# Attention stages of a two-layer decoder: earlier copies on ScalarE, SyncE's maxima rows, and rotary weights without TensorE

**Profile.** One profiled execution on the slowest core, in us unless ns is written; L12 is line 12 of the kernel. 1 busy time (PEld: TensorE's weight loads), 2 busy tenths in 40 slices (PEclk: granted clock), 3 DMA queues, 4 the chain that ended last, 5 costly groups with the idle time before them and its releaser, 6 DMA issues. The chain is left out here.

```text
span 1649.1 us, 44211 instructions
## 1 busy us (share of the span) xinstructions
PE 1381.9 (84%) x15744; PEld 1100.1 (67%) x15744; DVE 1138.1 (69%) x4095; ACT 798.6 (48%) x1969; POOL 743.5 (45%) x1085
## 2 busy tenths in 40 slices
PE   1688888847999997968999999999854787866998
PEld 0466666735666665946778777778643666656998
DVE  5567766478888754658887878877545666656777
ACT  1355554634555543415565556565432665543332
POOL 3776774145444311136666666666436444230000
PEclk9899999867999997979999999999975999967999
DMA  4423331036555410010000000000005444200000
GB/s 124 124 79 89 100 89 36 2 114 180 153 159 166 147 39 1 1 39 2 2 1 2 2 2 2 2 1 2 2 7 137 131 128 129 60 1 4 17 16 16
DMA packets 79768, 95.17 MB, mean 58 GB/s; under 512 B 11281, under 2 KB 70993, under 8 KB 74200
## 3 DMA queue, kind: packets, MB, share of 16 engines
q1 hardware_dynamic: 72488, 90.13, 18.9%
q10 hardware_dynamic: 7088, 2.51, 0.6%
HBM read 70.10 MB, written 21.00 MB: 55 GB/s over the span
## 5 line engine op out<-in xcount | busy, mean ns | idle before, releaser
L1233 POOL TENSOR_TENSOR rot_qk<-rot_turns 128x512 f32<-128x512 f32 x128 | 163.8, 1280 | 160.9 <-DVE rot_turns L1354 157.9
L602 ACT ACTIVATE cross_expT<-cross_scoreB 128x512 f32<-128x512 f32 x256 | 151.5, 600 | 131.6 <-PE cross_scoreB L792 117.9
L723 DVE CUSTOM_DVE_ANT_0 self_seen<-self_scoreA,v_causal 128x128 bf16<-128x128 f32 x512 | 113.5, 281 | 79.4 <-PE self_scoreA L792 79.4
L1271 ACT COPY rot_pT<-rot_turn 128x512 f32<-128x512 f32 x128 | 81.8, 639 | 161.5 <-PE rot_out L1432 156.3
L1224 POOL TENSOR_TENSOR rot_probs<-rot_probs,rot_inv 128x512 f32<-128x512 f32 x128 | 132.9, 1040 | 24.7 <-DVE rot_inv L1317 22.5
L1251 ACT ACTIVATE rot_probs<-rot_score,rot_negmax 128x128 f32<-128x128 f32 x512 | 142.1, 435 | 0.0
L723 DVE CUSTOM_DVE_ANT_0 cross_seen<-cross_scoreA,cross_mask_q 128x128 bf16<-128x128 f32 x512 | 117.4, 286 | 34.6 <-PE cross_scoreA L792 34.6
L716 DVE TENSOR_REDUCE cross_negmax<-cross_scoreA 128x4 f32<-128x512 f32 x128 | 87.5, 688 | 73.1 <-PE cross_scoreA L792 71.3
L1354 DVE TENSOR_TENSOR rot_turns<-rot_proj,v_rope_cos 128x512 f32<-128x512 f32 x128 | 87.8, 686 | 56.0 <-PE rot_proj L1007 55.9
L792 PE MATMUL cross_scoreA<-cross_ks,cross_qs 125*128 125x128 bf16 x1024 | 104.5, 228 | 21.3 <-DMA cross_ks<-mask_scratch 8.3
L505 POOL TENSOR_SCALAR_AFFINE_SELECT self_expT<-self_expT 128x512 f32<-128x512 f32 x128 | 80.4, 634 | 70.9 <-ACT self_expT L602 70.0
(11 more groups left out here) (306 smaller groups left out, 4007.5 us busy)
## 6 DMA issues: line engine op xcount, KB each, us to landing
stack_scratch<-cross_part SPq DMA_DIRECT2D x32, 384.0 KB, 2.6
cross_qs<-stack_scratch SPq DMA_DIRECT2D x64, 192.0 KB
cross_ks<-stack_scratch SPq DMA_DIRECT2D x64, 192.0 KB
stack_scratch<-self_part SPq DMA_DIRECT2D x16, 384.0 KB
self_qs<-stack_scratch SPq DMA_DIRECT2D x32, 192.0 KB
self_ks<-stack_scratch SPq DMA_DIRECT2D x32, 192.0 KB
v_w_up<-in_L_ffn_up_weights SPq DMA_DIRECT2D x9, 512.0 KB, 6.7
v_w_down<-in_L_ffn_down_weights SPq DMA_DIRECT2D x9, 512.0 KB, 7.5
```

The source lines that it names most:

```text
L602: act.activation(expT[:, j % 4, :], scoreB[j % 2][:], ACT.Exp).then_inc(exp_done, 1)
L723: dve.tensor_tensor_reduce(seen[:, (8 * k + u) % 3, i, :], scoreA[u % 2][:, i * S:(i + 1) * S], hidden, -1.0, 3e38, ALU.add, ALU.min, to[: ...
L1233: pool.tensor_tensor(qk[:, n % 2, u % 2, u // 2], turns[:, i % 2, 0], turns[:, i % 2, 1, ::-1, :], ALU.add).then_inc(rotated, 1)
L1271: act.copy(pT[:, un % 2, :], turnb[:]).then_inc(pT_ready, 1)
```

**Timings so far.**

| | before |
|---|---|
| time, median of 3 runs | 1645.86 us (1645.46 to 1646.17) |
| the profiled execution: its time, its span | 1650.84 us, 1649.1 us |
| mean granted TensorE clock | 0.932 |
| TensorE busy (matmul) | 1381.9 us, 84% |
| VectorE busy | 1138.1 us, 69% |
| ScalarE busy | 798.6 us, 48% |
| GpSimd busy | 743.5 us, 45% |
| first and last exponential, self | 63.1 and 296.7 us |
| first exponential of cross 0, last of cross 1 | 387.1 and 1451.8 us |

**Reference program.**

```python
# layer 0, self-attention and cross-attention: 16 heads of 8 features
scores = q @ k.T + mask            # self: causal; cross 0: a mask per batch and query; cross 1: a mask per batch
attn = softmax(scores)             # needs the row maximum of every query
o = attn @ v                       # per head, then an output projection or the residual
# layer 1, self-attention ("rotary"): 16 heads of 64 features
q = x @ wq.T + bq; k = x @ wk.T + bk; v = x @ wv.T + bv
q, k = rope(q, k)
```

**Change tried.**

- ScalarE's copies of the output bank (`copy_out`), and cross 0's second copy of the turned output, stand ahead of the exponential of their slot instead of behind it.
- In self-attention SyncE issues the DMAs of the maxima rows; ScalarE issued them. SyncE's loop is ordered anew for that: in a step the queries' stack, maxima rows of the second sequence, keys' stack, parts, maxima rows of the first.
- In cross 0 the last row of each rotary matrix is loaded to all 128 partitions, GpSimd subtracts it in SBUF, a DMA then writes the bias row over the last row, and ScalarE and VectorE split the result from SBUF. TensorE's matmuls for this, and their PSUM bank's use, go. The loads start one step later.

```diff
@@ scalar
+                    if u == 0 and masked and has(t - 6):
+                        copy_onT(t - 6, 1)
+                    if u == 3 and has(t - 5):
+                        copy_out(t - 5, 1)
                     if u == 5 and masked and has(t - 5):
                         copy_onT(t - 5, 0)
+                    if u == 7 and has(t - 4):
+                        copy_out(t - 4, 0)
                     if has(e):
                         i = 8 * e + j
                         act.wait_ge(b_ready, i + 1)
                         if i >= 4:
                             act.wait_ge(pv_done, i - 3)
                         act.activation(expT[:, j % 4, :], scoreB[j % 2][:], ACT.Exp).then_inc(exp_done, 1)
-                    if u == 0 and masked and has(t - 6):
-                        copy_onT(t - 6, 1)
...
-                    if u == 3 and has(t - 5):
-                        copy_out(t - 5, 1)
...
-                    if u == 7 and has(t - 4):
-                        copy_out(t - 4, 0)
@@ scalar, copy_turned_max
-                act.wait_ge(front_emptied, filled(f"max{b}", n))
-                act.dma_start(qs[MAXROW:MAXROW + 3, n % LANES, :, b * S:(b + 1) * S], mT[:, n % 2, b, :]).then_inc(
-                    m_rows[b][n % 2], 16)
+                if not own:
+                    act.wait_ge(front_emptied, filled(f"max{b}", n))
+                    act.dma_start(qs[MAXROW:MAXROW + 3, n % LANES, :, b * S:(b + 1) * S], mT[:, n % 2, b, :]).then_inc(
+                        m_rows[b][n % 2], 16)
@@ sync
             for t in range(STEPS):
+                if has(t - 2):
+                    lane_free(t - 2)
+                    stack_queries(t - 2, (t - 2) % LANES)
+                if own and has(t - 4):
+                    max_rows(t - 4, 1)
+                if has(t - 2):
+                    stack_keys(t - 2, (t - 2) % LANES)
+                if has(t - 1):
+                    write_parts(t - 1)
...
+                if own and has(t - 3):
+                    max_rows(t - 3, 0)
...
-                    if t == NP:
+                    if t == NP + 1:
                         for side in ("up", "down"):
                             sp.wait_ge(stage_chain[side], STAGE * 9)
                         for i, name in enumerate(LATE):
                             sp.dma_start(whole_weights(v, i), a[name]).then_inc(late_loaded[i], 16)
                             for half in range(2):
+                                sp.dma_start(last_spread(v, i, half), a[name][P - 1:P, half * 512:(half + 1) * 512].to_broadcast(
+                                    [P, 512])).then_inc(late_loaded[i], 16)
+                    for i, name in enumerate(LATE):
+                        if t == NP + 2 + (i + 1) // 2:
+                            sp.wait_ge(less_done, 2 * i + 2)
+                            sp.dma_start(whole_weights(v, i)[P - 1:P], a["L1_attn_b" + name[1]]).then_inc(bias_loaded[i], 16)
@@ gpsimd
+                    if masked and (t - NP, u) in less_at:
+                        i, half = less_at[t - NP, u]
+                        pool.wait_ge(late_loaded[i], 16 * 3)
+                        pool.tensor_tensor(half_of(i, half), half_of(i, half), last_spread(v, i, half), ALU.subtract).then_inc(less_done, 1)
@@ tensor
-                        pe.matmul(lateb[:], v["less_last"][:], whole_weights(v, i)[:, at], start=True, stop=False)
-                        pe.matmul(lateb[:], v["last_row"][:], bias_half(v, i, half), start=False, stop=True).then_inc(less_done, 1)
```

More of the change, by code:

```diff
@@ L356, in narrow_attention @@
             lateb = bank("lateb")
-            down_turned, up_high, less_done, highs, lows = (sem("down_turned"), sem("up_high"), sem("less_done"),
-                                                            sem("highs"), sem("lows"))
-            late_part = lambda t: (LATE[(t - NP - 1) // 2], (t - NP - 1) % 2) if 0 <= t - NP - 1 < 2 * len(LATE) else None
+            down_turned, up_high, less_done, highs = (sem("down_turned"), sem("up_high"), sem("less_done"),
+                                                            sem("highs"))
+            less_at = {(2, 1): (0, 0), (2, 3): (0, 1), (2, 5): (1, 0), (2, 7): (1, 1), (3, 1): (2, 0), (3, 3): (2, 1)}
+            split_at = {(3, 4): (0, 0), (3, 6): (0, 1), (4, 1): (1, 0), (4, 3): (1, 1), (4, 4): (2, 0), (4, 6): (2, 1)}
+            bias_loaded = several("bias_loaded", len(LATE))
+            half_of = lambda i, half: whole_weights(v, i)[:, half * 512:(half + 1) * 512]
             of_part = lambda name, low, half: v[name][:, low, 4 * half:4 * half + 4, :].rearrange("p j e -> p (j e)")
@@ L413, in set_rows, with max_rows, write_parts, lane_free @@
                     sp.dma_start(qs[56:59, r], ones).then_inc(ones_rows[r], 16)
-            for t in range(STEPS):
[L416 to L432, removed]
+            def max_rows(n, b):
+                sp.wait_ge(front_emptied, filled(f"max{b}", n))
+                sp.dma_start(qs[MAXROW:MAXROW + 3, n % LANES, :, b * S:(b + 1) * S], mT[:, n % 2, b, :]).then_inc(
+                    m_rows[b][n % 2], 16)
+            def write_parts(n):
+                sp.wait_ge(part3, n + 1)
+                if has(n - 2):
+                    sp.wait_ge(stacked[(n - 2) % LANES], STACKED * ((n - 2) // LANES + 1))
+                sp.dma_start(scratch[n % 2].rearrange("s c d h t -> (d h) (s c) t"),
+                             part[:, n % 2].rearrange("p s c t -> p (s c) t")).then_inc(scr_written[n % 2], 16)
+            def lane_free(n):
+                if n < LANES:
+                    set_rows(n)
+                sp.wait_ge(scr_written[n % 2], 16 * (n // 2 + 1))
+                if has(n - LANES):
+                    sp.wait_ge(b_ready, 8 * (n - LANES + 1))
+            for t in range(STEPS):
+                if has(t - 2):
[7 more added lines that the diff above has]
+                    write_parts(t - 1)
                 if cross and t and has(t + 1):
@@ L457, in _ @@
                             for half in range(2):
-                                sp.dma_start(bias_half(v, i, half), a["L1_attn_b" + name[1]][:, half * 512:(half + 1) * 512]
-                                             ).then_inc(late_loaded[i], 16)
+                                sp.dma_start(last_spread(v, i, half), a[name][P - 1:P, half * 512:(half + 1) * 512].to_broadcast(
[4 more added lines that the diff above has]
+                            sp.dma_start(whole_weights(v, i)[P - 1:P], a["L1_attn_b" + name[1]]).then_inc(bias_loaded[i], 16)
         @block.gpsimd
@@ L640, in _ @@
                         act.copy(v["W_down"][:].rearrange("p j d -> p (j d)"), lateb[:]).then_inc(highs, 1)
[L641 to L644, removed]
+                    if masked and (t - NP, u) in split_at:
+                        i, half = split_at[t - NP, u]
+                        act.wait_ge(less_done, 2 * i + half + 1)
+                        act.wait_ge(bias_loaded[i], 16)
+                        act.activation(of_part(LATE[i], 0, half), half_of(i, half), ACT.Copy, scale=late_scale[LATE[i]]).then_inc(highs, 1)
                     n = t - 2
@@ L751, in _ @@
                         dve.tensor_tensor(v["W_up"][:, 1, :], v["up_odd"][:], v["W_up"][:, 0, :].bitcast(F32), ALU.subtract)
[L752 to L756, removed]
+                    if masked and (t - NP, u - 1) in split_at:
+                        i, half = split_at[t - NP, u - 1]
+                        dve.wait_ge(highs, 2 * i + half + 2)
+                        dve.scalar_tensor_tensor(of_part(LATE[i], 1, half), half_of(i, half), late_scale[LATE[i]],
+                                                 of_part(LATE[i], 0, half).bitcast(F32), ALU.mult, ALU.subtract)
                     if masked and u in (0, 2, 4, 7) and 0 <= operation(t, u) < 54:
@@ L1018, in whole_weights, with last_spread @@
     return v["w_up"][:, i, :] if i < 2 else v["w_down"][:, 0, :]
[L1021 to L1024, removed]
+def last_spread(v, i, half):
+    return [v["w_down"][:, 1, half * FH:(half + 1) * FH], v["products"][:, half, :],
+            v["down_even" if half else "up_even"][:]][i]
 def butterfly_operation(eng, v, side, k, part, loaded, chain, other):
```

**Estimate beforehand.** TensorE, working in order, was taken to carry the attention stages, stopped by a few waits. Gains of 13 + 12 + 3 + 6 + 6 = 40 us, less a little for overlap, gave 1608 us, range 1592 to 1630 us.

**Effect.** The edit saved 1.7% of the run time.

The changed kernel took 1617.66 us (median of four runs, 1614.44 to 1623.44), the kernel before 1645.68 us beside it: a ratio of 0.9833, 95% interval 0.9802 to 0.9864, 28.0 us less. Measured once more later, it was 1624.21 us (1617.94 to 1626.90) against 1647.03 us, a ratio of 0.9864 (0.9843 to 0.9886), 22.8 us less. It is faster, by between 1.1% and 2.0% as the two intervals have it. The changed kernel's runs go with TensorE's mean granted clock: 1614.44 us at 0.938, 1615.39 at 0.936, 1619.94 at 0.935, 1623.44 at 0.933.

A forecast was written before the change was run, and what follows sets the result against it.

The forecast's parts named there:

- 13 in self: Self-attention: 13 us back of TensorE's 20.2 us wait for ScalarE's copy of the output bank, once that copy precedes the exponential.
- 3 + 6 + 6 in cross 0: Cross 0: 3 us from the copies, 6 from four rotary halves in the full stream, 6 from the last two beside the drain.
- 12 in cross 1: Cross 1: 12 us back, most of the 29.8 us that TensorE waited for the copy in the two cross-attentions.
- the main mechanism: Attention stages: the copy waits behind an exponential that waits for later matmuls; moving it ahead shortens TensorE's wait, adding none.
- lies off the path: Self-attention: SyncE sending the maxima rows frees ScalarE but was counted as no gain.
- The slower end that the prediction feared: Self-attention: keys held behind maxima rows in SyncE's queue land late, 3 us in each of 16 steps, about 1655 us.
- The drain's term: Cross 0 after attention: last two rotary halves, about 4 us each in series, now lie beside the drain; 6 us gained.
- The term for the four halves inside the full stream: Cross 0: four rotary halves leave TensorE's full stream, 8.8 us of matmuls, of which 6 us were counted.
- The copies, forecast at 3 us: Cross 0: copies of the output bank ahead of the exponential give 3 us, held down by waits for the maxima rows' transfer.
- that limit: Cross-attentions: the maxima rows' transfer holds gains down; in cross 0 the score product after the copy waited 0.59 us for it.

**Why the prediction was right, and where it missed.**

The forecast was 1608 us in a range of 1592 to 1630, by a sum of 40 us: 13 in self, 3 + 6 + 6 in cross 0 and 12 in cross 1. The kernel took 1617.66 us, 28.0 less than before. The direction and the main mechanism held. The main cause of the gain is that ScalarE's copies of the output bank no longer stand behind an exponential: moving them alone took 17.4 us off (1647.77 to 1630.38 us), and the whole change lowered TensorE's wait for them from 20.2 to 1.4 us in self and from 29.8 to 13.8 us in the cross-attentions. The second cause is the rotary weights: alone they took 13.5 us off. The two together, without the third part (SyncE sending self's maxima rows), took 27.3 us off, less than their sum of 30.9.

Stage by stage, for all kernels measured, those with the same work in a stage in one column (us, one profile each; in self "both" is copies and SyncE's rows, in cross 0 copies and rotary weights):

| | as before | copies ahead | SyncE's rows or rotary alone | both |
|---|---|---|---|---|
| self: projection begins at | 308.1, 304.5 | 298.1, 296.2 | 301.4 (rows) | 292.9, 293.7, 294.6 |
| cross 0 takes | 306.9, 303.8 | 303.6 | 295.4 (rotary) | 292.9, 292.8, 293.8 |
| cross 1 takes | 235.9, 237.7, 236.7 | 227.3, 229.6, 226.6, 230.5 | | |

**Self, forecast 13 us.** The table gives 12.6 (means of 306.3 and 293.7). The size was right, its cause only in part, and so the size was partly luck: it was forecast for the copies, which alone gave about 9 us (306.3 to 297.2). The prediction said that letting SyncE send the maxima rows frees ScalarE but lies off the path. That step failed: sent by SyncE alone they took 6.2 us off the kernel, and with only the copies moved TensorE still waited 10.4 us for the copy. ScalarE had to issue the transfer of the first maxima, 0.73 us each, just ahead of that copy. The issue does not count as busy, so it isn't in ScalarE's share of the time. With copies and rows both moved, other waits of TensorE in self stood behind the old one:

```profile
PE self_frontb L882 <- POOL self_mpart L521: 6.1, 14, 1.1
PE self_outb L858 <- DVE self_inv L708: 5.4, 16, 0.8
...
PE self_outb L858 <- ACT self_raw L593: 1.4, 3, 0.5
```

The first was 2.0 us before, and 5.0 us with only the copies moved; the second was not on the list in either. Together they take back 9.5 of the 18.8 us that the copy gave. The slower end that the prediction feared, keys landing late behind the rows in SyncE's queue, did not come: TensorE waited for the keys once in self, 8.2 us in place of 7.3. Whether the rows are worth anything in the whole kernel on top of the rest stays open: with them it took 28.0 and 22.8 us off on two occasions, without them 27.3 on another, though self itself ended about 2 to 3 us earlier with them.

**Cross 0, forecast 3 + 6 + 6 us.** 305.4 to 293.2 us by the table's means, 12.2 in place of 15. The drain's term, 6 us for the last two halves, was sized a little low. VectorE's timeline in the drain of the kernel before, from the last moments of x to the start of the next norm (start, duration, [idle before]):

```profile
630.51 0.30 DVE L700 BATCH_NORM_AGGREGATE v_moments<-cross_stats 128x2 f32<-128x6 f32 x2
633.19 0.69 DVE L755 SCALAR_TENSOR_TENSOR v_wvT<-cross_lateb,v_wvT 128x512 fp32r<-128x512 f32 x1 [2.38 <-ACT v_wvT L644]
637.79 0.69 DVE L755 SCALAR_TENSOR_TENSOR v_wvT<-cross_lateb,v_wvT 128x512 fp32r<-128x512 f32 x1 [3.91 <-ACT v_wvT L644]
639.69 0.18 DVE L89 TENSOR_SCALAR v_vareps<-v_moments 128x32 f32<-128x32 f32 x1 [1.21 <-PEq L48]
```

and in the changed kernel:

```profile
608.60 0.30 DVE L728 BATCH_NORM_AGGREGATE v_moments<-cross_stats 128x2 f32<-128x6 f32 x2
610.11 0.18 DVE L89 TENSOR_SCALAR v_vareps<-v_moments 128x32 f32<-128x32 f32 x1 [1.21 <-PEq L48]
```

The two last halves stood between the end of attention and the next stage, one after the other; the gap shrank from 9.18 to 1.51 us start to start, 7.7 us where 6 were forecast. GpSimd's six subtractions, 1.27 us each, were done at 593.0 us, and ScalarE took the first of them at 596.05: nothing waited. The term for the four halves inside the full stream was sized too high: with the rotary weights' change alone cross 0 took 295.4 us, its drain's gap 1.51 us. Against the two profiles as before that is 11.5 us less with 7.7 of them in the gap, and 8.4 us less with 6.9 in the gap (8.45 us there), so only 1.5 to 3.8 us are left for the four halves, not 6. Their 8.8 us of matmuls in a full stream did not come back whole. The copies, forecast at 3 us, gave cross 0 about 2: 305.4 to 303.6 us alone, 295.4 to 293.2 on top of the rotary weights. Single profiles of the same cross 0 differ by up to 3.1 us, so these two sizes are rough.

**Cross 1, forecast 12 us.** It gave 8.3 (236.8 to 228.5 by the means), and this term was sized too high. The kernel before waited 28.8 us for the copy here, the changed one 13.8 us. A slot of the changed kernel shows why so much stays (timeline of ScalarE, its DMA issues, and TensorE):

```profile
1295.52 0.25 ACT L582 CAST cross_mT<-cross_frontb 48x128 bf16<-48x128 f32 x1
...
1295.79 0.73 ACTq L585 DMA_DIRECT2D cross_qs<-cross_mT  x1
...
1296.62 0.37 ACT L597 COPY cross_oS<-cross_outb 128x256 f32<-128x256 f32 x1 [0.86 <-ACT cross_mT L582]
...
1297.14 0.65 PE L866 MATMUL cross_outb<-cross_expT,cross_vals 128*32 128x128 f32 x16 [1.06 <-ACT cross_oS L597]
...
1300.57 0.40 PE L820 MATMUL cross_scoreB<-cross_qs,cross_ks 128*128 128x128 bf16 x4 [1.93 <-DMA cross_qs<-cross_mT]
```

ScalarE casts the turned maxima and issues the rows' transfer before it copies, and TensorE stands 1.06 us. Of the 15 us that the copy did give, the rows took back almost half: issued at 1295.79 and waited for until 1300.57, they were 4.8 us away, and TensorE now comes for them sooner. The total of that wait is 17.8 us; in three profiles whose cross 1 is that of before it is 9.1, 13.0 and 11.3 us, 11.1 in the mean, so 6.7 us came back. Putting the copy ahead of the cast and the issue as well removed its wait wholly and gained nothing, as the wait for the rows rose from 16.8 to 31.4 us. So once the copy is out of the way, cross 1 is held by the way of the maxima; the prediction named that limit and let it take too little.

Why 12 KB take 4.8 us, the DMA packets in the trace show in good part. SyncE had issued the keys' stack, two transfers of 192 KB and two smaller ones, from 1292.81 to 1294.99 us, behind the queries' stack. The 8 KB packets of these stacks ran until 1298.99 us; the packets of the rows ran from 1298.89 to 1299.43 us, 3.1 us after their issue, and TensorE began 1.1 us after the last of them. Of the 32 such transfers in cross 1 of the changed kernel, 11 had no stack packet under way between their issue and their first packet: they began 1.4 us after the issue. The 19 with more than 20 stack packets in that time began 1.9 to 4.7 us after it, 2.7 in the median. The Trainium skill, "DMA: Bandwidth & Descriptors", section "Issuing engines are not separate DMA queues", says that transfers from different engines run on the same 16 DMA engines and interleave. The trace agrees: the rows of cross 1 have a queue of their own, and begin 3.1 in place of 1.4 us after their issue all the same. That cross 1 would be faster without the stacks in the way is not shown, as no run took them away.

**The sum.** 12.6, 12.2 and 8.3 us make 33.1 us against the 40 forecast, and the medians say 28.0 and 22.8. The remainder goes with the granted clock, which the sum left out: the changed kernel's other runs had mean clocks down to 0.929, and on each occasion a lower clock was a longer run. Whether the clock is the cause is not shown. The kernel's profiles were taken of its quickest executions, so what the clock does in the slower ones was not seen.

**What to carry to other kernels.**

On an in-order engine an instruction whose input is ready belongs ahead of one that still waits, and the issue of a DMA counts as an instruction ahead of it although no busy share shows it. Look at what stands directly ahead of the waited-for copy, issues included. But if the issue is itself waited for, as in cross 1, putting the copy ahead of it only moves the wait: there 13.2 us for the copy became 14.6 us more for the rows. Before counting a removed wait as gained, look at which wait comes next on the same engine: here small waits for GpSimd and VectorE took back half of it in self, and the transfer of a 12 KB block of rows almost half in cross 1. Work that a stage's drain does one piece after the other can be worth its whole length once it lies beside the drain (7.7 us here); matmuls taken out of a full stream were worth less than their busy time.

**What the runs showed of the hardware.**

- Issuing a transfer held ScalarE for 0.73 us (its median over the 64 issues in the cross-attentions was 729 ns), and in the slot above its next instruction started 0.86 us after the last one had ended.
- The first packet of a 12 KB transfer of rows came 1.4 us after its issue when no 8 KB packet of the stacks, on another queue, was under way in between, and 2.7 us after it in the median when more than 20 were.
- TensorE's clock was low after long waits for the rows. In the kernel with the copy ahead of the maxima, TensorE waited 4.96 us for the rows in one slot:

```profile
1305.17 0.61 PE L822 MATMUL cross_scoreB<-cross_qs,cross_ks 128*128 128x128 bf16 x4 [4.96 <-DMA cross_qs<-cross_mT]
...
1306.91 1.08 PE L868 MATMUL cross_outb<-cross_expT,cross_vals 128*32 128x128 f32 x16
...
1310.68 0.65 PE L868 MATMUL cross_outb<-cross_expT,cross_vals 128*32 128x128 f32 x16
```

  The sixteen weighing matmuls behind it took 1.08 us, the next sixteen in the same place of the pipeline 0.65 us; the granted clock of the stretch from 1298.5 to 1310.5 us was 0.72, with 1 the higher of its levels, 2.4 GHz, and 0.5 the lower, 1.2 GHz. So here the wait was followed by a stretch at the lower level, and the time lost was more than its own length. The Trainium skill, "TensorE: Matmul & The Clock Gate", section "Part 1: The HAM clock gate (the "warmup" mystery)", puts it as "the default state is throttled, and activity releases the throttle"; the trace agrees, with 0.72 in the stretch of the wait and 1.08 us back to 0.65 us after it.
- One kernel's times spread by 9 and 11 us in the two cases of ten or more runs, and within a kernel they went roughly with the mean granted clock of each run: on one chip the kernel before took 1643.38 us at 0.937 and 1649.36 us at 0.932, but at 0.933 anything from 1646.31 to 1652.46 us.
